# A causal mask built per key block, and new instruction orders, in a two-layer attention kernel

## The edit

The mask of a step was built from shifted identities and mask rows: product `a` wrote columns from `a*32` to 128 of each head. Now product `a` writes only its own 32 columns of each head, from a 0/1 step matrix (`below_rows`) and a 32 x 32 identity scaled by the mask value.

```diff
-        ident_rows = sb("ident_rows", [P, I, P], BF16)
-        mask_rows = sb("mask_rows", [P, I, P], BF16)
+        below_rows = sb("below_rows", [P, I, P], BF16)
+        mask_rows = sb("mask_rows", [P, R], BF16)
...
-                    step.done(pool.affine_select(out=ident_rows[rows, :, :], in_=ident_rows[rows, :, :], compare_op=ALU.not_equal,
-                                                 fill=1.0, base=0, pattern=[[R, I], [-1, P]], channel_multiplier=1))
+                    step.done(pool.affine_select(out=below_rows[rows, :, :], in_=below_rows[rows, :, :], compare_op=ALU.is_ge,
+                                                 fill=1.0, base=0, pattern=[[-R, I], [1, P]], channel_multiplier=-1))
...
-                        heads = ps[:, at + m, :].rearrange("p (c k) -> p c k", k=P)[:, :, a * R:P]
-                        pe.matmul(heads, ident_rows[rows, a, :],
-                                  mask_rows[rows, a, a * R:P].unsqueeze(1).broadcast_to([R, FT * E, P - a * R]),
+                        heads = ps[:, at + m, :].rearrange("p (c k) -> p c k", k=P)[:, :, a * R:(a + 1) * R]
+                        pe.matmul(heads, below_rows[rows, a, :],
+                                  mask_rows[rows, :].unsqueeze(1).broadcast_to([R, FT * E, R]),
                                   start=(a == 0), stop=False, skip_group_check=True)
-                    yield P - a * R
+                    yield R
```

The lists of steps of all five engines are reordered, and PSUM banks are given anew. On TensorE, single streams are joined into runs of two, a lane being one stream or several one after the other (`itertools.chain`). One item of the middle, before and after:

```diff
-            together(scores1_t(5, 1, 0, 0), scores1(6, 1, 1, 2))
-            turn_gated(7, 4)
-            turn_max0(9, 6)
-            pv1(4, 1, 5)
-            together(scores1(6, 1, 0, 0), scores1_t(5, 0, 1, 2))
-            together(scores1(6, 0, 0, 4))
-            lora(7, 7)
-            together(scores1_t(5, 1, 1, 0), scores0(10, 0, 2))
-            together(scores0_t(9, 1, 4))
-            turn_xh1(8, 7)
-            together(scores1(6, 0, 1, 0))
-            together(scores0_t(9, 0, 2))
...
+            together(scores1(6, 1, 1, 2), scores1_t(5, 1, 0, 0))
+            pv1(4, 1, 4)
+            turn_in(2, 5)
+            turn_gated(7, 6)
+            together(chain(scores1(6, 1, 0, 0), scores1(6, 0, 0, 4)), scores1_t(5, 0, 1, 2))
+            turn_max0(9, 6)
+            lora(7, 7)
+            together(scores0(10, 0, 2), scores1_t(5, 1, 1, 0))
+            turn_xh1(8, 6)
+            together(scores0_t(9, 1, 4))
+            together(scores0_t(9, 0, 2), scores1(6, 0, 1, 0))
```

The loads at the start, in the DMA queue's order:

```diff
+            load_x(4)
+            load_x(3)
+            load_kv(0)
+            load_x(2)
             load_x(0)
+            load_k0(0)
             load_x(1)
-            load_x(2)
-            load_k0(0)
-            load_x(3)
+            load_x(5)
             load_k0(1)
-            load_k0(2)
-            load_constants()
-            load_x(4)
-            load_kv(0)
-            load_kv(1)
-            load_x(5)
-            load_kv(2)
             load_weight(0)
             load_weight(1)
+            load_k0(2)
+            load_kv(1)
+            load_constants()
+            load_kv(2)
```

More of the change, by code:

```diff
@@ L1 @@
 from contextlib import ExitStack
+from itertools import chain
 import concourse.bass as bass
@@ new lines, in _ @@
+            dequant_hid(2)
+            a1_(14)
+            keep_amax_hid(3)
+            keep_amax_hid(4)
+            keep_amax_hid(5)
+            add_output(0)
+            a1_(15)
+            keep_amax_hid(6)
+            dequant_hid(3)
+            dequant_hid(4)
+            dequant_in(10)
+            add_output(1)
+            dequant_in(11)
+            keep_amax_hid(7)
+            dequant_in(12)
+            add_output(2)
+            rms_(14)
+            keep_amax_hid(8)
+            dequant_in(13)
@@ new lines, in _ @@
+            dequant_hid(5)
+            keep_amax_hid(9)
+            add_output(3)
+            add_output(4)
+            keep_amax_in(14)
+            dequant_hid(6)
+            rms_(15)
+            keep_amax_in(15)
+            add_output(5)
+            keep_amax_hid(10)
+            dequant_hid(7)
+            keep_amax_hid(11)
+            dequant_hid(8)
+            add_output(6)
+            dequant_hid(9)
+            keep_amax_hid(12)
+            dequant_hid(10)
+            dequant_in(14)
@@ new lines, in _ @@
+            turn_q0(1, 5)
+            together(scores0(1, 0, 6))
+            together(scores0(1, 1, 4))
+            turn_max0(0, 2)
+            turn_q0(2, 1)
+            together(chain(scores0_t(0, 1, 2), scores0(2, 1, 4)), chain(scores0_t(0, 0, 6), scores0(2, 0, 0)))
+            turn_max0(1, 7)
+            pv0(0, 0, 0)
+            pv0(0, 1, 0)
+            together(scores0_t(1, 1, 2), scores0_t(1, 0, 6))
+            turn_max0(2, 5)
+            turn_u0(0, 1)
+            turn_q0(3, 2)
@@ L1288, in _ @@
+            together(scores0_t(2, 0, 0), chain(scores0_t(2, 1, 4), scores0(3, 1, 6)))
+            weight_total(3)
+            pv0(1, 0, 4)
+            pv0(1, 1, 4)
+            together(scores0(3, 0, 0))
+            turn_xh1(0, 2)
+            turn_u0(1, 6)
+            turn_q0(4, 4)
             pv0(2, 0, 7)
+            turn_max0(3, 6)
+            ff(0, 0)
             pv0(2, 1, 7)
-            ff(0, 6)
+            together(scores0(4, 0, 4), scores0_t(3, 1, 2))
             turn_u0(2, 7)
-            turn_max0(3, 5)
@@ new lines, in _ @@
+            pv1(2, 0, 3)
+            pv0(6, 1, 2)
+            pv1(2, 1, 3)
+            turn_gated(5, 4)
+            turn_u0(6, 0)
+            turn_in(0, 5)
+            turn_q0(8, 6)
+            lora(5, 1)
+            together(chain(scores1(4, 1, 1, 4), scores1_t(3, 1, 1, 0)),
+                     chain(scores1_t(3, 1, 0, 2), scores1(4, 1, 0, 6), scores1(4, 0, 0, 2)))
+            together(scores1_t(3, 0, 1, 4))
+            turn_xh1(6, 1)
+            together(scores0(8, 0, 6))
+            together(chain(scores0_t(7, 1, 2), scores1(4, 0, 1, 0)), scores0_t(7, 0, 4))
@@ new lines, in _ @@
+            pv1(8, 1, 7)
+            together(chain(scores1(10, 1, 0, 0), scores1(10, 0, 0, 4)), scores1_t(9, 0, 1, 2))
+            lora(11, 6)
+            together(scores0(14, 0, 2), scores1_t(9, 1, 1, 0))
+            turn_max0(13, 5)
+            together(scores1(10, 0, 1, 6))
+            turn_xh1(12, 1)
+            together(scores0_t(13, 0, 2), scores0_t(13, 1, 4))
+            ff(12, 6)
+            together(scores0(14, 1, 2), scores1_t(9, 0, 0, 0))
+            turn_max1(10, 7)
+            pv0(13, 0, 4)
@@ new lines, in _ @@
+            pv0(13, 1, 4)
+            pv1(9, 0, 0)
+            pv1(9, 1, 0)
+            together(scores1(11, 1, 1, 2))
+            turn_q0(15, 7)
+            turn_gated(12, 4)
+            turn_u0(13, 1)
+            lora(12, 6)
+            turn_in(7, 2)
+            together(chain(scores1(11, 1, 0, 0), scores1(11, 0, 0, 2), scores1_t(10, 1, 0, 4)), scores1_t(10, 0, 1, 6))
+            turn_max0(14, 1)
+            turn_xh1(13, 0)
+            together(chain(scores0(15, 0, 2), scores0_t(14, 0, 4)), chain(scores1_t(10, 1, 1, 6), scores0_t(14, 1, 0)))
@@ L1576, in _ @@
-            lora(15, 6)
-            together(scores1_t(13, 1, 1, 0))
-            together(scores1(14, 0, 1, 2))
+            together(chain(scores1(12, 1, 0, 0), scores0_t(15, 0, 6)), scores1_t(11, 1, 1, 2))
+            turn_xh1(14, 0)
+            together(scores0_t(15, 1, 2), scores1(12, 0, 0, 4))
+            ff(14, 6)
+            together(scores1(12, 0, 1, 4))
+            together(scores1_t(11, 0, 0, 0))
+            pv0(15, 0, 2)
+            pv0(15, 1, 2)
+            pv1(11, 0, 4)
+            turn_max1(12, 0)
@@ new lines, in _ @@
+            turn_u0(15, 5)
+            together(scores1(13, 1, 1, 2))
+            together(scores1_t(12, 1, 0, 0))
+            pv1(11, 1, 4)
+            turn_gated(14, 5)
+            together(scores1(13, 1, 0, 0))
+            together(scores1_t(12, 0, 1, 2), scores1(13, 0, 0, 4))
+            lora(14, 6)
+            turn_xh1(15, 7)
+            together(scores1_t(12, 1, 1, 0))
+            together(scores1_t(12, 0, 0, 2), scores1(13, 0, 1, 4))
+            ff(15, 7)
+            pv1(12, 0, 4)
@@ L1579, in _ @@
+            pv1(12, 1, 4)
+            together(scores1(14, 1, 0, 0))
+            turn_gated(15, 5)
+            turn_max1(13, 4)
+            turn_in(9, 6)
+            turn_in(10, 3)
+            lora(15, 7)
+            together(scores1_t(13, 1, 0, 4), chain(scores1(14, 1, 1, 0), scores1_t(13, 0, 1, 2)))
+            together(scores1(14, 0, 1, 6))
+            together(scores1_t(13, 0, 0, 4))
+            together(scores1(14, 0, 0, 0), scores1_t(13, 1, 1, 2))
             pv1(13, 0, 7)
             pv1(13, 1, 7)
-            turn_in(11, 6)
@@ new lines, in _ @@
+            together(scores1_t(14, 1, 1, 2))
+            turn_in(11, 1)
+            pv1(14, 0, 0)
+            turn_max1(15, 7)
+            pv1(14, 1, 0)
+            together(scores1_t(15, 0, 0, 2))
+            together(chain(scores1_t(15, 1, 1, 6), scores1_t(15, 0, 1, 0)), scores1_t(15, 1, 0, 4))
```

(138 more changed lines are left out.)

1920 lines of the change are left out of this document (838 added, 1082 removed).

## The program it belongs to

```python
x = x + causal_attention(layernorm(x), ctx, ctx)        # 16 heads of 16
x = x + base_ffn(layernorm(x)) + top2_lora(layernorm(x)) # 8 experts, rank 16
x = x + gamma * channel_attention(layernorm(x), ctx, ctx) # 8 heads over the 128-axis, scores 256 x 256
x = x + bitlinear(gelu(bitlinear(rmsnorm(layernorm(x))))) # 256 -> 1024 -> 256, quantised
```

## Baseline

| what | before |
|---|---|
| median of 3 runs (us) | 366.99 (366.82 to 373.35) |
| span of the profiled execution (us) | 363.4 |
| TensorE busy (us, share of span) | 316.9 (87%) |
| VectorE busy | 282.5 (78%) |
| ScalarE busy | 235.3 (65%) |
| GpSimd busy | 203.8 (56%) |
| DMA moved | 22.70 MB, mean 62 GB/s |

### One profiled run, no edit

How to read it: one execution, slowest core, us unless ns; L and a number is a source line. 1 busy time by engine, 2 the same in 40 slices (tenths; PEclk the granted TensorE clock), 3 DMA queues, 4 the chain that set the end, 5 groups by cost and what they waited for, 6 DMA issues and landing times.

```text
span 363.4 us, 10645 instructions
## 1 busy us (share of the span) xinstructions
PE 316.9 (87%) x3724; PEld 200.9 (55%) x3730; DVE 282.5 (78%) x646; ACT 235.3 (65%) x373; POOL 203.8 (56%) x443
## 2 busy tenths in 40 slices
PE   0489879999999999998999999999999987887764
PEld 0267555665556666665657666666654544445553
DVE  7586988867785778777888878787677673899992
ACT  1244855464767566675767576576756668999892
POOL 7677967425654456574756555556753332456453
PEclk9979999999999899999999999999999999899999
DMA  4791200001120212030211121110111111021111
GB/s 135 264 344 57 67 21 18 2 6 48 57 75 31 77 32 76 31 91 18 90 45 61 46 74 39 28 45 17 47 46 46 63 47 55 35 63 42 60 43 58
DMA packets 22451, 22.70 MB, mean 62 GB/s; under 512 B 6144, under 2 KB 18048, under 8 KB 22400
## 3 DMA queue, kind: packets, MB, share of 16 engines
q1 hardware_dynamic: 22400, 22.04, 18.8%
HBM read 15.61 MB, written 6.42 MB: 61 GB/s over the span
## 4 chain that ended last, share of the span: by engine, by line
PE 35%; issue 16%; DVE 15%; DMA 14%; POOL 9%; ACT 6%; SPq 4%; POOLq 0%; ACTq 0%; DVEq 0%
PE ps L1120 6%; DMA rz_kept<-rz 5%; PE ps L1144 5%; DVE max L2196 5%; DMA z<-u_kept 4%; DMA rz_all<-rz_kept 4%; PE ps L1177 4%; PE ps L1101 4%; PE ps L1212 3%; PE ps L1076 3%; SPq L396 2%; POOL a L679 2%; PE ps L1066 2%; PE ps L1164 2%; POOL rstd L643 1%
## 5 line engine op out<-in xcount | busy, mean ns | idle before, releaser
L1745 ACT ACTIVATE p<-ps 128x1024 f32<-128x1024 f32 x64 | 64.5, 1024 | 48.2 <-PE ps L1149 48.0
L2196 DVE TENSOR_REDUCE max<-ps 128x4 f32<-128x1024 f32 x64 | 76.5, 1216 | 12.9 <-PE ps L1120 12.5
L1144 PE MATMUL ps<-q,k 32*128 32x256 f32 x512 | 66.1, 402 | 5.1 <-ACT max_t L1740 3.7
L1120 PE MATMUL ps<-k,q 32*128 32x512 f32 x256 | 63.8, 628 | 0.6 <-DVE max L2196 0.3
L1144 PEld LDWEIGHTS ps<-q,k 32*128 32x128 f32 x512 | 41.7, 185 | 18.3 <-issue 9.1
L2189 DVE TENSOR_REDUCE max<-ps 128x8 f32<-128x1024 f32 x32 | 38.5, 1220 | 12.7 <-PE ps L1076 12.1
L1697 ACT ACTIVATE p<-ps 128x1024 f32<-128x1024 f32 x32 | 32.6, 1021 | 18.2 <-PE ps L1106 18.1
L613 POOL TENSOR_SCALAR_AFFINE_SELECT p<-p 128x1024 f32<-128x1024 f32 x32 | 35.1, 1110 | 10.0 <-ACT p L1697 10.0
L1101 PE MATMUL ps<-q,k 32*128 32x128 f32 x512 | 36.5, 286 | 1.1 <-ACT max_t L1691 0.5
L1177 PE MATMUL ps<-p,v 128*32 128x256 f32 x512 | 34.7, 392 | 0.3 <-ACT p L1745 0.3
L1101 PEld LDWEIGHTS ps<-q,k 32*128 32x128 f32 x512 | 32.6, 195 | 3.6 <-ACT p L1697 1.5
(11 more groups left out here) (134 smaller groups left out, 696.6 us busy)
## 6 DMA issues: line engine op xcount, KB each, us to landing
kv_in<-in_kv SPq DMA_DIRECT2D x16, 256.0 KB, 2.9
u_kept<-u SPq DMA_DIRECT2D x16, 256.0 KB, 2.0
k<-in_kv SPq DMA_DIRECT2D x32, 64.0 KB
wide_rows<-in_w SPq DMA_DIRECT2D x4, 512.0 KB, 9.6
uz<-u_kept SPq DMA_DIRECT2D x32, 64.0 KB
rz_all<-rz_kept SPq DMA_DIRECT2D x16, 128.0 KB
out<-xs SPq DMA_DIRECT2D x16, 128.0 KB, 1.7
xs<-in_x SPq DMA_DIRECT2D x1, 768.0 KB, 8.4
```

The source lines that it names most:

```text
L1120: pe.matmul(ps[:, at + m, :], q1[rows, b % Q_BUFS, f * P:(f + 1) * P], k1[rows, n, :, :].rearrange("p e l -> p (e l)"), start=True, stop=True,
L1144: pe.matmul(ps[:, at + m, e * D:(e + 1) * D], k1[rows, n, e, k * P:(k + 1) * P], q1[rows, b % Q_BUFS, :], start=(e == 0), stop=True, skip_ ...
L1745: act.activation(p1[:, k, h * HALF:(h + 1) * HALF, :, :].rearrange("p i e q -> p (i e q)"), wide(at).rearrange("p m c -> p (m c)"), ACT.Ex ...
L2196: dve.tensor_reduce(max1[:, f, h * HALF:(h + 1) * HALF, :].rearrange("p i e -> p (i e)"), wide(at).rearrange("p m (e k) -> p (m e) k", k=D ...
```

## On the chip

Faster: a run takes 6.0% less time than it did.

The kernel after takes 346.13 us (median of 4 runs, 345.63 to 349.2). The kernel before, run again beside it, takes 369.52 us (366.82 to 373.35). The ratio is 0.9396, with a 95% interval of 0.9324 to 0.9469: 6.0% faster, which is 22 us of 367 (a share of the time is turned into us with 367). Differences are therefore given from the traces too, in which the kernel after has a span of 344.0 us and the kernel before one of 363.4.

The account below looks back on a forecast made before the run. In the steady stretch TensorE was taken as the limit (busy 47.75 of 50 us), until VectorE's 13.3 us an item holds. The terms summed as 367 - 10 - 7 + 1 - 2 + 4 = 353 us, range 341 to 366.

Parts of the forecast that it names:

- The mask: TensorE's steady stretch: four mask products a row tile all become 128 columns wide, saving 0.63 us an item, 10 us over sixteen.
- The lanes: TensorE: row-tile steps without a partner fall from four of twelve to one or two an item, saving 7 us.
- The new orders as a cost: All queues: new orders give back some of the gain as waits, about 4 us.
- The start: Start: first block's input lies behind about 1.3 MB of other loads, constants on GpSimd get shorter; taken as +1 us.
- The tail: Tail: VectorE's, 35.81 of 43.4 us against TensorE's 29.44; work unchanged, the new order may gain 2 us.
- The case for slower: Steady stretch: five queues wait on each other, 1 us an item; late first input adds 4; about 376 us, chance 0.11.

## Review

### Why the prediction came out near, and where it was wrong

The forecast was 353 us (341 to 366), faster, with two chances in three; measured were 346.13 us and a ratio of 0.9396. The direction held, but that the total came near is luck in good part: its wrong terms lean both ways. The forecast gave 10 us to the mask and 4 to all new orders together; measured were 4 to 7 for the mask, behind the new orders, and about 15 for the orders. Below, "by the ratios" is a difference of two ratios to the kernel before, turned into us, and "by the traces" a difference of the spans of two profiled executions.

The main cause is the new order of the lists, not the narrow mask. With the wide mask put back alone into the new kernel the ratio to before was 0.9577 and the traced time 348.3 us: 15.1 of the 19.4 us between the traces (363.4 and 344.0) come without the narrow mask, and 15.5 of 22 by the ratios. With the narrow mask alone in the old kernel the ratio was 0.9927, with an interval that reaches 1.0004, and the traced time 363.7 us.

**The mask, forecast 10 us.** The mechanism was right only behind the new orders, and there the mask measured 4.3 us by the traces and 6.6 by the ratios; in the old orders it was 2.7 by the ratio and nothing by the traces. I priced it by the busy time that the trace gives to its lines. Those products run on two row tiles (quarters of TensorE's rows that take separate products) beside a partner on the other two, and with the narrow mask alone the group falls from 33.4 to 10.8 us while TensorE's busy time falls by 3.8. One of the two mask steps of an item was hidden under the single step behind it (1.19 us to the next job with either mask). The other got 0.30 us shorter, and the weighted sums behind it then waited 0.34 us for an exponential whose scores came no sooner. Over seven steady items TensorE's busy time fell by 3.0 us and its idle time grew by 2.8; in the new orders the busy time fell by 2.3 and the idle time stayed. This agrees with what the Trainium skill says ("Perfetto Trace Analysis", section Identifying the Most-Contended Engine): the busy share of matrix products is a poor measure of how close a kernel is to the peak, because they are pipelined. Here TensorE was busy 47.75 of 50 us before and 48.55 after, with 631 and 674 products.

**The lanes, forecast 7 us.** This step, that joining single steps on idle row tiles shortens TensorE's list by 0.6 us an item, failed. I counted one item where the change has few single steps; over the whole list they go from 66 to 49 only. And a step that stands alone in the list was not alone on the engine: joined in the old order, with nothing else changed but the narrow mask, such a pair took 1.92 us as before, since the single step had already run beside its neighbour's last products. That kernel was slower, by 3.9 us in the traces and 7 by the ratios (1.012 against 0.9927): the next step's mask had to wait for an exponential that still read its banks, its row tiles idled 0.7 us, and the step took 1.60 us and not 1.19. The Trainium skill ("TensorE: Matmul & The Clock Gate", section Part 3: Packing small matmuls — row/col tiling) has products on different row tiles run at once; the traces agree, with the mask starting 0.05 us after its partner, but only where its banks are free.

**The new orders as a cost, forecast 4 us of waits.** This is the step that failed most, and with its sign. In the steady part an item went from 16.65 us to 15.89, and with the wide mask to 16.2. With the narrow mask in both, the new orders took 3.5 us of TensorE's idle time away over seven items and 0.9 us of its busy time. In the old order TensorE stopped seven times in seven items, 0.3 us each, for the copy of the transposed maxima, and with the narrow mask as often for an exponential. In the new order the first kind is gone, one of the second is left, and four stops of the mask for an exponential, 1.9 us in all, are the largest that remain: transposes and weighted sums now stand in the list where the copy and the exponentials run. That each of these moves does its share was not tested one by one.

**The start, forecast +1 us.** The first input does come later, and VectorE waits 1.84 us for it, but memsets that filled that time before were moved behind it. The first sum of the first attention came at 28.0 us, not 34.1; but in four other kernels with the same start it came at 31.5 to 32.7, so the order is worth some 2 us, and the rest is that TensorE's products ran at full pace some 9 us earlier in this one execution. With the old start put back alone the kernel lost 7.8 us by the traces and 10.8 by the ratios, the waits at the joint of the two orders and a fall of the granted clock included.

**The tail, forecast -2 us.** The tail gained 6. I took it for VectorE's, whose work is unchanged: it is 74 us in either kernel. But that sum did not set the time, as VectorE's idle time fell from 21.7 to 15.9 us, and TensorE was just as busy (76.6 us before, 72.9 after). With the old tail put back VectorE's idle time was 21.7 us again.

The case for slower does not add up as written, either: 353 with 16 us of waits and 4 us of late input is 373, not 376. It did not come about.

What stays open: the shares of start, middle and tail. Put back one at a time they cost 10.8, 16.6 and 12.7 us by the ratios, nearly twice the gain. The times of the marker in the two traces (the product at the end of the first attention, once an item) give 7.3 us up to item 7, 6.0 from there to item 15 and 6.0 behind it.

A second theory of mine fell too: a loop of 17 us an item over GpSimd, the DMA queue and three DMA round trips, which the chain of waits (the profile's path back from the last instruction) shows in the old order. With its `z` loads moved ahead of the two jobs that stood in their way the ratio was 0.9963, no better than without. That loosened the loop by 0.8 us only, so it says less than it might; but the way over TensorE and its two stops was as long, 16.67 us.

### What to carry to other kernels

Where products overlap on row tiles, price a shorter one by the time from its start to the next job that has to wait for it, and look what the job behind that needs; busy time of a line is no price. A chain of waits shows one path, and a second of the same length can lie beside it, so shortening one wait may buy nothing. A step that has no partner in the list may still overlap with its neighbours; look in the timeline before you count its idle lanes as a gain. Before you count a new order as a loss, list the stops that repeat every item on the engine that sets the pace, and see whether the new order puts work into them. And compare one trace with others that share a stretch before you credit that stretch to the change.

### What the hardware showed that I had not expected

The granted clock of TensorE falls towards half (1.2 of 2.4 GHz) for some us, at places that change with the order. With the narrow mask alone it fell at 50 us, after TensorE had been busy 3.21 of 4 us; the kernel before kept full speed there after 2.77 of 4. Stretches of the narrow mask alone, then of before:

```profile
46.00:50.00 4.00, 3.21 (x56) 2.48 (x56) 3.93 (x12) 1.97 (x4) 2.72 (x4) 1.00 0.02 4
50.00:54.00 4.00, 3.63 (x20) 2.45 (x21) 2.04 (x5) 1.61 (x3) 1.71 (x4) 0.58 0.01 2
54.00:58.00 4.00, 3.66 (x28) 2.08 (x28) 1.38 (x9) 1.73 (x5) 1.17 (x2) 0.57 0.12 37
```

```profile
46.00:50.00 4.00, 2.77 (x48) 2.04 (x40) 3.93 (x10) 1.78 (x4) 2.60 (x4) 1.00 0.00 0
50.00:54.00 4.00, 3.31 (x27) 2.13 (x28) 2.49 (x8) 2.08 (x6) 2.75 (x5) 1.00 0.07 21
54.00:58.00 4.00, 3.95 (x61) 2.84 (x62) 3.35 (x11) 1.51 (x4) 2.40 (x6) 1.00 0.06 18
```

From 50 to 58 us the narrow mask's kernel started 48 products and the kernel before 88. From item 2 to item 3, in which that lies, the marker took 22.2 us with the narrow mask and 19.9 before. The kernel after has its fall at 112 us: 0.50 up to 120 us, with 61 products begun, and 102 in the kernel with the old tail, whose steps are the same there and whose clock stayed at 1.00. From item 6 to item 7 the marker took 22.2 us in the kernel after and 16.9 in that one. So a fall went with 2 to 5 us more in its stretch, by these two pairs of single executions; what it costs the whole was not measured, and part of what the narrow mask is worth in the old orders may be hidden by one.

At the start the pace of the products changes without the rows showing it: at a granted clock of 1.00 from 18 to 30 us in both, the same 32 products took about 1.3 us in the kernel after and 2.2 in the kernel with the old tail, where they reached that pace some 9 us later. Item 0 comes 3.5 us earlier by it in that one execution, and the change has no part in that, as the two kernels have the same steps up to there.
